# Attention with a channel mix: the mix with channels on partitions, slice by slice, inside the last key block

## What was changed

The separate stage is gone. The accumulator in DRAM starts as the input with channels on partitions (a new kernel input, copied by DMA), so every slice's context is accumulated onto it. In the last block a slice's context is added on VectorE to the loaded accumulator, and the slice goes on with channels on partitions: sums over channels by additions on GpSimd and one matmul with a matrix of ones, normalization with per-query factors repeated over the 8 channel groups, the shift by one query along the free axis, and the three products as six units of 32 matmuls of 228 columns, put between the key tiles of the slices that follow. ScalarE copies the third product out of PSUM, VectorE multiplies it by the gate, and GpSimd's DMA adds it to the output. The last two slices run on after the last tile; the last one has its additions and its centring on VectorE.

```diff
--- before.py
+++ after.py
+F0 = (NBLK - 1) * NSL
+LASTN = NIT + 23
...
-    out_h = nc.dram_tensor("out", [2048, D], F32, kind="ExternalOutput")
+    xres_h = nc.dram_tensor("xres", [128, NSL * GW], F32, kind="ExternalInput")
+    out_h = nc.dram_tensor("out", [128, NSL * GW], F32, kind="ExternalOutput")
...
+    first = [KPB * (F0 + f) + 16 for f in range(NSL - 1)] + [KPB * (SEGS - 1) + 12]
+    mix_after = {}
+    for f, n0 in enumerate(first):
+        steps = (4, 9, 11, 13, 13, 15, 16) if f < NSL - 1 else (4, 13, 14, 15, 15, 17, 18)
+        for key, o in zip(("ST", "FK0", "FK1", "FR0", "FR1", "FV0", "FV1"), steps):
+            mix_after.setdefault(n0 + o, []).append((key, f))
     stream = list(start)
-    for n in range(NIT):
-        stream += [("S", n, 0), ("S", n, 1)] + ([after[n]] if n in after else [])
+    for n in range(LASTN):
+        if n < NIT:
+            stream += [("S", n, 0), ("S", n, 1)] + ([after[n]] if n in after else [])
+        stream += mix_after.get(n, [])
...
+    def ctx_free(e, s, hf):
+        if s > F0:
+            e.wait_ge(s_x1, 2 * (s - 1 - F0) + 1 + hf)
+        elif s:
+            e.wait_ge((s_ea, s_ed)[hf], s)
...
+        def sums(f):
+            b = begin(("ST", f))
+            if f < NSL - 1:
+                e.wait_ge(s_rh, f + 1)
+            else:
+                e.wait_ge(s_tv, 6)
+            e.matmul(bank(b, 2 * W), ones[:], srhs[:], start=True, stop=True).then_inc(s_fill, 1)
+
+        def product(key, f, w, xin, h):
+            b = begin((key, f))
+            for q in range(4):
+                o = (b + q // 2) * 512 + (q % 2) * W
+                for cj in range(8):
+                    r = e.matmul(ps[:, o:o + W], w[:, cj * D + (4 * h + q) * 128:cj * D + (4 * h + q) * 128 + 128],
+                                 xin[:, cj * W:(cj + 1) * W], start=(cj == 0), stop=(cj == 7))
+            r.then_inc(s_fill, 1)
+
+        def mix(key, f):
+            if key == "ST":
+                sums(f)
+            elif key in ("FK0", "FK1"):
+                if f == 0:
+                    e.wait_ge(d_fl[0], 16)
+                e.wait_ge(s_mk, f + 1)
+                product(key, f, wkT, xk, int(key[2]))
+            elif key in ("FR0", "FR1"):
+                if f == 0:
+                    e.wait_ge(d_fl[1], 16)
+                e.wait_ge(s_mr, f + 1)
+                product(key, f, wrT, diff, int(key[2]))
+            else:
+                if f == 0:
+                    e.wait_ge(d_fl[2], 16)
+                e.wait_ge(s_sq, 2 * f + 2)
+                product(key, f, wvT, kact, int(key[2]))
+
+        late = {NIT: range(278, 282), NIT + 1: (282, 283), NIT + 2: (284, 285), NIT + 3: (286, 287)}
...
+            for key, f in mix_after.get(n, []):
+                mix(key, f)
...
+            def square_x1(f):
+                e.wait_ge(s_x1, 2 * f + 2)
+                if f:
+                    e.wait_ge(s_rh, f)
+                e.activation(xsq[:], x1[f % 2][:], AF.Square).then_inc(s_xq, 1)
+
+            def copy_sums(f):
+                b = drain_of(("ST", f))
+                if f:
+                    e.wait_ge(s_xc, f)
+                    e.wait_ge(s_va, f)
+                else:
+                    e.wait_ge(d_ca, 16 * F0)
+                e.activation(stc[:], bank(b, 2 * W), AF.Copy, scale=1.0 / D).then_inc(s_dr, 1)
+
+            def rstd_mix(f):
+                e.wait_ge(s_va, f + 1)
+                e.activation(smv[:, 0:W], smv[:, 0:W], AF.Ln, bias=epsb[:, 0:1]).then_inc(s_l2, 1)
+                e.wait_ge(s_l2, f + 1)
+                if f:
+                    e.wait_ge(s_mu, f)
+                e.activation(smv[:, W:2 * W], smv[:, 0:W], AF.Exp, scale=-0.5).then_inc(s_r2, 1)
+
+            def mix_drain(key, f):
+                b, h = drain_of((key, f)), int(key[2])
+                src = psap(b * 512, [[512, 2], [1, 2 * W]])
+                part = slice(h * 4 * W, (h + 1) * 4 * W)
+                if key[1] == "K":
+                    e.activation(kact[:, part], src, AF.Relu).then_inc(s_dr, 1)
+                    e.wait_ge(s_dr, use[key, f] + 1)
+                    e.activation(kact[:, part], kact[:, part], AF.Square).then_inc(s_sq, 1)
+                elif key[1] == "R":
+                    if f < NSL - 2:
+                        e.wait_ge(s_t1, f + 2)
+                    else:
+                        e.wait_ge(s_tm, 2 * f)
+                    e.activation(rsg[:, part], src, AF.Sigmoid).then_inc(s_dr, 1)
+                else:
+                    if f:
+                        e.wait_ge(d_oa[h], 16 * f)
+                    e.activation(tmul[h][:], src, AF.Copy).then_inc(s_dr, 1)
...
+            def add_x1(f):
+                x, m = x1[f % 2], KPB * (F0 + f) + KPB - 1
+                e.wait_ge(d_xa[f % 2], 16 * (f // 2 + 1))
+                for hf in range(2):
+                    e.wait_ge(s_cx, 2 * m + 1 + hf)
+                    half = ap(x, hf * 4 * W, [[2 * W, 2], [1, 2 * W]])
+                    e.tensor_tensor(half, psap(2048 + 1024 * hf, [[512, 2], [1, 2 * W]]), half,
+                                    op=OP.add).then_inc(s_x1, 1)
+
+            def variance(f):
+                e.wait_ge(s_dr, use["ST", f] + 1)
+                e.tensor_tensor(smv[:, 0:W], stc[:, 0:W], stc[:, 0:W], op=OP.mult).then_inc(s_m2, 1)
+                e.wait_ge(s_m2, f + 1)
+                e.tensor_tensor(smv[:, 0:W], stc[:, W:2 * W], smv[:, 0:W], op=OP.subtract).then_inc(s_va, 1)
+
+            def normed(f):
+                col0 = ap(xnm, 0, [[W + 1, 8]])
+                if f == 0:
+                    e.memset(col0, 0.0).then_inc(s_c0, 1)
+                else:
+                    e.wait_ge(s_mr, f)
+                    e.tensor_copy(col0, ap(xnm, W, [[W + 1, 8]])).then_inc(s_c0, 1)
+                e.wait_ge(s_c0, f + 1)
+                e.wait_ge(s_r2, f + 1)
+                if f < NSL - 1:
+                    e.wait_ge(s_xc, f + 1)
+                else:
+                    e.wait_ge(s_v8, 1)
+                e.tensor_tensor(ap(xnm, 1, [[W + 1, 8], [1, W]]), ap(x1[f % 2], 0, [[W, 8], [1, W]]),
+                                ap(smv, W, [[0, 8], [1, W]]), op=OP.mult).then_inc(s_mu, 1)
+                e.wait_ge(s_mu, f + 1)
+                if f == 0:
+                    row0 = ap(xnm, 1, [[W + 1, 8]])
+                    e.tensor_scalar(row0, row0, cvec[:, 32:33], None, op0=OP.mult).then_inc(s_v8, 1)
+                    e.wait_ge(s_v8, 1)
+                else:
+                    e.wait_ge(s_fill, use["FR1", f - 1] + 1)
+                e.tensor_tensor(ap(diff, 0, [[W, 8], [1, W]]), ap(xnm, 1, [[W + 1, 8], [1, W]]),
+                                ap(xnm, 0, [[W + 1, 8], [1, W]]), op=OP.subtract).then_inc(s_df, 1)
+
+            def mix_k(f):
+                e.wait_ge(s_df, f + 1)
+                if f:
+                    e.wait_ge(s_fill, use["FK1", f - 1] + 1)
+                for g in range(8):
+                    r = e.scalar_tensor_tensor(xk[:, g * W:(g + 1) * W], diff[:, g * W:(g + 1) * W], cvec[:, 24 + g:25 + g],
+                                               xnm[:, g * (W + 1):g * (W + 1) + W], op0=OP.mult, op1=OP.add)
+                r.then_inc(s_mk, 1)
+
+            def mix_r(f):
+                e.wait_ge(s_mk, f + 1)
+                for g in range(8):
+                    r = e.scalar_tensor_tensor(diff[:, g * W:(g + 1) * W], diff[:, g * W:(g + 1) * W], cvec[:, 16 + g:17 + g],
+                                               xnm[:, g * (W + 1):g * (W + 1) + W], op0=OP.mult, op1=OP.add)
+                r.then_inc(s_mr, 1)
...
+            def gate(f, h):
+                e.wait_ge(s_dr, use["FV%d" % h, f] + 1)
+                e.tensor_tensor(tmul[h][:], tmul[h][:], rsg[:, h * 4 * W:(h + 1) * 4 * W], op=OP.mult).then_inc(s_tm, 1)
...
+                if n in first and n != first[-1]:
+                    add_x1(first.index(n))
...
+                for f, n0 in enumerate(first):
+                    if n == n0 + 5:
+                        variance(f)
+                        if f == NSL - 1:
+                            last_centre()
+                    if n == n0 + 7:
+                        normed(f)
+                    if n == n0 + 9:
+                        mix_k(f)
+                    if n == n0 + 11:
+                        mix_r(f)
+                for f, n0 in enumerate(first[:-1]):
+                    for h in range(2):
+                        if n == n0 + 16 + h:
+                            gate(f, h)
...
+        for f in range(NSL):
+            e.dma_start(ctxd.ap()[:, f * GW:(f + 1) * GW], xres_h.ap()[:, f * GW:(f + 1) * GW]).then_inc(d_in, 16)
...
+        def trees(f):
+            x = x1[f % 2]
+            e.wait_ge(s_x1, 2 * f + 2)
+            if f == 0:
+                e.wait_ge(d_ca, 16 * F0)
+            elif f >= 2:
+                e.wait_ge(s_tm, 2 * (f - 1))
+            e.tensor_tensor(stmp[:], x[:, 0:4 * W], x[:, 4 * W:8 * W], op=OP.add).then_inc(s_tp, 1)
```

(220 more changed lines are left out.)

226 lines of the change are left out of this document (12 added, 214 removed).

## The program it belongs to

```python
# x: (4, 4096, 1024) fp32, 8 heads of 128; layernorm has no gain and no bias
h = layernorm(x);  q, k, v = h @ Wq + bq, h @ Wk + bk, h @ Wv + bv
x = x + softmax(q k^T / 32) v                    # by head
y = layernorm(x);  y_prev = y shifted by one row, zero before the first
xr = mu_r * y + (1 - mu_r) * y_prev              # mu: one value a channel
xk = mu_k * y + (1 - mu_k) * y_prev
x = x + sigmoid(xr @ W_r^T) * (relu(xk @ W_k^T)**2 @ W_v^T)
```

## Where the time went without the edit

| what | value |
|---|---|
| time, median of 3 runs | 1268.46 us (1264.72 to 1272.69) |
| profiled execution | 1266.34 us, span 1264.8 us |
| TensorE matmul busy | 1046.9 us, 83% |
| VectorE busy | 870.5 us, 69% |
| ScalarE busy | 902.7 us, 71% |
| GpSimd busy | 59.4 us, 5% |
| chain that ended last | TensorE 49%, ScalarE 18%, VectorE 13%, issue 10%, DMA 6% |

### Its profile

The page is one execution under the profiler, slowest core; times in us unless marked ns, Lnnn a source line. Parts: engine busy times, 40 slices in busy tenths (PEclk is TensorE's granted clock), DMA queues, the critical chain, the costliest instruction groups (busy, mean ns, idle before and its releaser), DMA issues.

```text
span 1264.8 us, 23249 instructions; the slowest of 8 cores (1250.8 to 1264.8 us)
## 1 busy us (share of the span) xinstructions
PE 1046.9 (83%) x7530; PEld 702.0 (56%) x7530; DVE 870.5 (69%) x917; ACT 902.7 (71%) x1190; POOL 59.4 (5%) x97
## 2 busy tenths in 40 slices
PE   3897788889997998998788998977777646998998
PEld 2353355555555666666566666655566534565554
DVE  5310576455579887788987777798799956665663
ACT  2555566677778899888889888899899824455442
POOL 2002000000000000000000000000000010000000
PEclk9899899899999999999999999999999968999999
DMA  9846238411136355538865623449565370334401
GB/s 284 271 38 58 60 76 159 74 54 46 45 95 150 75 122 74 112 66 161 138 110 69 116 46 60 75 65 261 74 147 113 68 155 1 104 118 147 132 36 68
DMA packets 110981, 130.38 MB, mean 103 GB/s; under 512 B 80304, under 2 KB 93760, under 8 KB 109904
## 3 DMA queue, kind: packets, MB, share of 16 engines
q1 hardware_dynamic: 106560, 97.36, 34.3%
q0 software_dynamic: 4304, 31.52, 13.3%
HBM read 82.64 MB, written 52.50 MB: 107 GB/s over the span
## 4 chain that ended last, share of the span: by engine, by line
PE 49%; ACT 18%; DVE 13%; issue 10%; DMA 6%; SPq 2%; ACTq 1%; DVEq 0%; POOL 0%; POOLq 0%
PE ps L320 13%; ACT eg L609 11%; PE ps L313 8%; PE ps L395 8%; PE ps L413 7%; PE ps L490 4%; DMA qd<-qst 2%; PE ps L479 2%; DVE eg L887 2%; PE ps L468 2%; DMA xt<-x 2%; DVE xr L974 2%; DMA qsl<-qd 2%; DVE xk L967 2%; SPq L1148 2%
## 5 line engine op out<-in xcount | busy, mean ns | idle before, releaser
L609 ACT ACTIVATE eg<-ps 128x912 bf16<-128x912 f32 x576 | 515.1, 931 | 22.7 <-PE ps L395 15.8
L395 PE MATMUL ps<-qsl,kT 128*128 128x228 bf16 x2304 | 322.6, 264 | 97.6 <-ACT eg L609 67.1
L413 PE MATMUL ps<-eg,vN 128*128 128x228 bf16 x2304 | 311.5, 266 | 3.3 <-DVE cxo L896 2.7
L395 PEld LDWEIGHTS ps<-qsl,kT 128*128 128x128 bf16 x2304 | 201.3, 98 | 192.6 <-issue 160.0
L887 DVE TENSOR_TENSOR eg<-eg,rr 128x3648 bf16<-128x3648 bf16 x144 | 295.4, 2052 | 6.8 <-ACT rr L620 6.8
L870 DVE TENSOR_TENSOR d<-eg 128x1824 bf16<-128x1824 bf16 x144 | 159.1, 1105 | 137.0 <-ACT eg L609 137.0
L413 PEld LDWEIGHTS ps<-eg,vN 128*128 128x128 bf16 x2304 | 228.4, 99 | 12.3 <-issue 4.1
L320 PE MATMUL ps<-xnT,wk 128*128 128x512 bf16 x512 | 119.3, 389 | 20.2 <-ACT eg L609 13.2
L313 PE MATMUL ps<-wv,xnT 128*128 128x512 bf16 x512 | 123.4, 385 | 0.0
L320 PEld LDWEIGHTS ps<-xnT,wk 128*128 128x128 bf16 x512 | 49.3, 100 | 84.0 <-issue 32.3
L880 DVE TENSOR_TENSOR den<-d 128x912 f32<-128x912 bf16 x72 | 79.8, 1109 | 13.0 <-DVE d L875 12.8
(11 more groups left out here) (100 smaller groups left out, 839.5 us busy)
## 6 DMA issues: line engine op xcount, KB each, us to landing
ctxd<-cxo POOLq DMA_DIRECT2D x27, 912.0 KB, 7.3
qsl<-qd SPq DMA_DIRECT2D x34, 456.0 KB, 8.0
xt<-x SPq DMA_DIRECT2D x24, 512.0 KB, 5.5
x<-x SPq DMA_DIRECT2D x17, 512.0 KB, 6.3
ctxd<-cxo SPq DMA_DIRECT2D x9, 912.0 KB, 5.1
out<-x SPq DMA_DIRECT2D x16, 512.0 KB, 2.8
cxi<-ctxd SPq DMA_DIRECT2D x9, 512.0 KB
xs<-x SPq DMA_DIRECT2D x8, 512.0 KB, 13.1
```

The lines of the kernel that those rows point to most:

```text
L395: r = e.matmul(ps[:, o:o + W], kT[blk % 2][:, g * 1024 + kk * 128:g * 1024 + kk * 128 + 128], qsl[:, (s % 2) * GW + g * W:(s % 2) * GW + ( ...
L413: r = e.matmul(ps[:, o:o + W], vN[blk % 2][:, kk * D + g * 128:kk * D + g * 128 + 128], src[:, (m % 2) * GW + g * W:(m % 2) * GW + (g + 1) ...
L609: e.activation(eg[(n // 2) % RING][:, o:o + 4 * W], psap((u % 2) * 1024, [[512, 2], [1, 2 * W]]), AF.Exp, scale=1.0 / 32.0).then_inc(s_dr, 1)
```

## On the chip

Change in run time: +8.0%.

The kernel with the change takes 1370.08 us (median, 1365.64 to 1376.2); the kernel before, beside it, 1269.2 us. The ratio is 1.080 with a 95% interval of 1.0746 to 1.0855: slower by 8%, where 1212 us were forecast.

A forecast was written before the change was run, and what follows sets the result against it. TensorE was to become the limit, 35 us a slice. Mix start near 879 us, six and a half slices of 34 to 37 to 1108, then 71 + 9, 16 and 8 us: about 1212 us, range 1182 to 1250.

The forecast's parts named there:

- What each engine has to do: Last key block with the mix put in: per slice TensorE 35, VectorE 31, ScalarE 30 us of work.
- The step from there to the length of a slice: Last key block: TensorE's 35 us becomes the limit; with three in-order engines so close, 37 us a slice.
- GpSimd's additions as the way to slower: Mix: additions come late, hold TensorE's queue at the sums, 8 us in each of nine slices; about 1284 us; slower 0.07.
- The start: Mix begins 20 key tiles into the last block, near 879 us, at 18 to 20 us a slice.
- The price of a product's matmul: Mix products: 256 columns took 119 ns, so 228 take about 106; 192 matmuls, 20.4 us a slice.
- The last three slices and the end: After 1108 us: products and late context 71 + 9 us, gaps 16 us, last gate and store 8 us.

## Review

### Why the prediction was wrong

The change made the kernel slower, 1370 against 1269 us, mainly because a slice of the last key block took 51.8 us in place of the forecast 34 to 37. Two causes make up most of that, and they hide each other. VectorE, TensorE and ScalarE, each in the order of its program, wait for one another round a ring (VectorE's mix of xk, TensorE's product, ScalarE's drain of it ahead of the reciprocal, VectorE's scaling); and GpSimd's additions and centring stretch VectorE's instructions. With the ring's two orders changed alone (the mix of xk right behind the normalization, the reciprocal ahead of the drains) the kernel took 1334 us, with GpSimd's sums and centring cut to one or two of 8 channel groups alone 1347, with both 1277 and 40.9 us a slice: 93 us together, where the single gains, 36 and 23, add up to 59. (Counted from the last context eviction before the mix, which leaves out the scatter of the start, it is 94 against 36 and 32.) The nine copies of the input into the accumulator, with the accumulations that replace the first stores, cost another 36 to 42 us before the mix begins: with plain stores in their place the kernel, otherwise as in the run with both, took 1234 us.

The profiled run passed the forecast by 157 us: 50.6 of them before the mix's first matmul (929.6 us, where the forecast had 879), 98.6 between it and the last key tile (328 us in place of 229), and 7.7 behind it.

Point by point:

- *What each engine has to do*, forecast as TensorE 35, VectorE 31 and ScalarE 30 us a slice, was right: 34.5, 32.6 and 30.3 us in the run with both mended.
- *The step from there to the length of a slice* is the one that failed. The forecast took the busiest engine's 35 us and allowed a margin of 2 ("with three in-order engines so close I take 37"), as if the three queues ran ahead of each other freely. But the order of each queue was in the change: the mix of xk stood behind the next slice's addition, scaling and gate on VectorE, and the reciprocal that VectorE's next scaling needs stood behind the drain of the product that waits for that mix. One turn cost TensorE 7.0, ScalarE 8.6 and VectorE 7.3 us of idling, and a second stop came at the variance, where ScalarE waited 3.8 us for VectorE. In all TensorE was busy 36.1 us of a slice and waited 15.1.
- *GpSimd's additions as the way to slower* named the right engine and mostly the wrong path. The forecast's rival had them come late and hold TensorE's queue at the sums, 8 us in each slice. That happened once in the kernel as it is (7.3 us in the first slice), and with the order mended for 1.9 us a slice. What they do above all is hold VectorE: a 228-column product that takes 0.40 us took 4.25 while GpSimd centred, a scaling 4.60 in place of 2.05. VectorE's share of a slice was 41.4 us with the order mended and full GpSimd work, 32.6 with short. The Trainium skill, GPSIMD Engine Reference, section Key points, says that GpSimd shares its SBUF interfaces with VectorE and contends with VectorE instructions that have two SBUF inputs; this trace agrees, and the 4.25 us beside the 0.40 is such an instruction. The sum had priced VectorE's instructions from a stretch in which GpSimd was nearly idle (2.6 of 50 us).
- *The start was left out.* The forecast let the mix begin near 879 us, with the first three key blocks as long as in the kernel before. The nine copies, 8.4 MB, keep the DMA engines full at 110 to 160 us, where the first block waits for its inputs, and the last eviction before the mix comes 44 us later. Of these, 28 are gone at the first eviction, when no accumulation has run yet, so the copies alone cost that. One copy a slice in place of nine at once gave back only 8.5 of the 44; leaving them out, with plain stores in place of the first accumulations, gave back all but 3: there, with order and GpSimd mended too, the mix's first matmul came at 881.2 us. How the other 16 us divide between copies and accumulations isn't shown.
- *The price of a product's matmul*, 106 ns, held where TensorE was fed: a product of 32 took 3.31 us, but 5.21 after a wait of 7 us. The mean granted clock over the slices was 0.92 with the change as it is, 0.90 with the order alone mended and 1.00 with order and GpSimd mended. The same matmuls kept TensorE busy 37.6 us a slice at 0.90 and 34.5 at 1.00, so 3 of the 7 us a slice between these two runs lie in that.
- *The last three slices and the end* were forecast at 104 us after the last tile, and took about 112 (1257 to 1369 us).

Why 40.9 us and not 37 a slice is still open. In that run TensorE is busy 34.5 us and waits 6.3, always for ScalarE, which itself waits 10.4 us a slice, nearly all for TensorE; so what is left lies in the hand-offs between these two. With products of half the size a slice took 36.5 us, with 9.2 of waiting for ScalarE. That doesn't tell whether the two PSUM slots between them are the reason.

So the fusion gains where its costs are taken out: without copies, with the order mended and with short GpSimd work the kernel took 0.973 of the time before. That kernel leaves out the input and most of the sums and the centring, so it shows what could be had if these came for nothing, and is not a version; no run shows a complete kernel that is faster than before.

### What to carry to other kernels

When work is put between the instructions of a running pipeline, adding up each engine's time gives only the floor: write down, for each hand-off, what stands ahead of it in its own queue, and look for a ring in which each engine's next instruction waits for another's. Work moved to an idle GpSimd isn't free while VectorE is the one to be relieved; price VectorE's instructions from a stretch in which GpSimd works as it will. And when two causes share one slack, mend both before judging either: here the single gains were 36 and 23 us, and the two together gave 93. Bulk copies that are put on the DMA queues belong in the sum too, at the stage in which they run: here they moved the start of the mix by some 40 us.

### What the runs showed of the hardware

A VectorE instruction with two SBUF inputs can last until the GpSimd instruction beside it ends: 228 columns took 4.25 us and ended 0.25 us after GpSimd's centring, against 0.40 us alone and 0.86 beside a centring of an eighth of the size. The addition for the denominator took 4.70 us beside the centring, against 1.11. The kernel before had no row of this: there GpSimd's arithmetic took 1 to 32 columns, and the rest was issuing transfers. GpSimd's own fp32 addition of 912 columns took 2.43 us, about twice VectorE's 1.1 us for the same size.
